# Routing of three batches moved from the feed-forward into the attention loop of the next batch

## The edit

A class `Routing` holds the steps of one batch's bias, norm, logits, choice, rank and sending. For batches 0 to 2 these steps stand in the lists of the next batch's second, third and fourth pairs of heads: bias, statistics and norm in the first of them, turns, logits, softmax and choice in the second, rank, slots and the sends in the third. `x_stage` holds the normed rows and is what is sent. In the feed-forward only batch 3 is routed, and its steps lie between the chunks of shared tiles 0 to 3; the padding rows are written before the last sends are waited for; a shared tile's projection down is issued one chunk later, and tiles 4 to 7 are turned one tile ahead. The routed weights' first pieces are loaded at the start of the feed-forward instead of during the attention. At the end each tile of returned rows has a buffer of its own (over the routed weights), so that all eight reads are issued at once.

The core of the diff:

```diff
-SCALAR_LAG = {"x": 0, "q": 2.0, ...
+SCALAR_LAG = {"norm": 0, "keep": 0, "row": 2.0, "softmax": 0, "x": 0, "q": 2.0, ...
+VECTOR_LAG = {"stats": 0, "moments": 0, "row": 3.0, "logit": 2.0, "shift": 0, "pick": 0, "rank": 2.0, "slots": 0, ...
+def routing_steps(steps, route):
...
+    if route == 1:
+        for k in range(4):
+            insert(22.5 + 3 * k, dict(kind="stats", k=k))
+        insert(34.5, dict(kind="moments"))
+        for k in range(4):
+            insert(49.5 + 3 * k, dict(kind="norm", k=k))
+        for t in range(2):
+            insert(66.25 + 6 * t, dict(kind="keep", t=t))
+    if route == 2:
+        for at, bank, t, c in ((6.5, 1, 0, 0), (12.5, 3, 0, 1), (36.5, 2, 1, 0), (38.5, 3, 1, 1)):
+            insert(at, dict(kind="row", t=t, c=c, bank=bank, banks=1, frees=("a_low", 2 * t + c + 1)))
+        for t, (at, bank) in enumerate(((17.5, 3), (42.5, 1))):
+            insert(at, dict(kind="logit", t=t, bank=bank, banks=1, frees=("a_read", t + 1)))
+        insert(46.5, dict(kind="shift"))
+        insert(49.5, dict(kind="softmax"))
+        for part in range(4):
+            insert(53.5 + 5 * part, dict(kind="pick", part=part))
+    if route == 3:
+        insert(6.5, dict(kind="rank", bank=1, banks=1, frees=("a_placed", 1)))
+        insert(12.5, dict(kind="slots"))
+class Routing:
...
+    def wait(self, engine, name, b, i):
+        wait_alone(engine, self.passed, self.sems[name], b * self.per[name] + i)
+    def link(self, dve, b, k, made):
+        made.then_inc(self.sems["a_link"], 1)
+        self.wait(dve, "a_link", b, k)
+    def logits(self, pe, b, t, bank):
...
+        for i in range(self.TT):
+            for c in range(self.DC):
+                for x in range(2):
+                    made = pe.matmul(dst[:, i, :], self.tokT[x][:, c, i * P:(i + 1) * P], self.router2[:, c, :],
+                                     start=c == 0 and x == 0, stop=c == self.DC - 1 and x == 1)
+    def send(self, pool, b, choice, k, rows):
+        pool.indirect_dma_start(self.x_disp[:], bass.IndirectOffsetOnAxis(ap=self.slot_index[:, choice, k:k + 1], axis=0),
+                                rows[:, k, :], None).then_inc(self.sems["a_sent"], 16)
@@ TensorE, attention (ScalarE and VectorE alike) @@
+                    with pe.Fori(1, ROUTES + 1) as g:
+                        run(g, STEPS)
                     with pe.Fori(0, B - 1) as b:
-                        with pe.Fori(1, PAIRS - 1) as g:
+                        with pe.Fori(ROUTES + 1, PAIRS - 1) as g:
                             run(b * PAIRS + g, STEPS)
                         run(b * PAIRS + PAIRS - 1, LAST_STEPS, b + 1)
                         run(b * PAIRS + PAIRS, STEPS)
+                        for k in range(ROUTES):
+                            run(b * PAIRS + PAIRS + 1 + k, ROUTE_STEPS[k], route=b)
@@ GpSimd, attention @@
+                        if part == 1:
+                            bias_of(n, route, 0)
                         divide(n, 0, 0)
+                        if part == 1:
+                            bias_of(n, route, 2)
...
                         divide(n, 0, 1)
+                        if part == 3:
+                            send_half(route, 0, 0)
...
                         divide(n, 1, 0)
+                        if part == 3:
+                            send_half(route, 0, TB // 2)
...
                         divide(n, 1, 1)
+                        if part == 3:
+                            send_half(route, 1, 0)
...
+                        if part == 3:
+                            send_half(route, 1, TB // 2)
@@ TensorE, feed-forward: logits(0) to logits(7), four ranks and shared(0) to shared(3) become @@
+                front("T", 0)
+                chunk(0, 0)
+                chunk(0, 1)
+                front("F", 6)
+                chunk(0, 2)
                 logits(6)
                 front("F", 7)
                 logits(7)
+                front("T", 1)
+                chunk(1, 0)
+                chunk(1, 1)
+                front("T", 2)
+                chunk(1, 2)
+                chunk(2, 0)
+                rt.rank(pe, LAST, rankB)
+                chunk(2, 1)
                 front("T", 3)
+                chunk(2, 2)
+                chunk(3, 0)
+                chunk(3, 1)
+                chunk(3, 2)
+                project_down(EARLY - 1, SC - 1)
@@ SyncE, feed-forward @@
                 sp.wait_ge(tabled, 1)
-                for b in range(BATCHES):
-                    sp.wait_ge(disp_sent[b], 16 * 2 * NB)
                 sp.wait_ge(pads_set, 3)
...
                 sp.wait_ge(pads_in, (E + 1) * 16)
+                sp.wait_ge(sent, (LAST + 1) * rt.per["a_sent"])
...
-                load_y(0)
-                load_y(1)
                 for j in range(TILES):
-                    if j + 2 < TILES:
-                        load_y(j + 2)
+                    sp.dma_start(yb[j], rows[:, j * TT:(j + 1) * TT, :]).then_inc(yb_in[j], 16)
```

More of the change, by code:

```diff
@@ L56 @@
 TURN_BUFFERS = 3
-SCALAR_LAG = {"x": 0, "q": 2.0, "k": 2.0, "v": 2.0, "score": 4.0, "turn": 1.5, "unit_end": 0.5}
-VECTOR_LAG = {"x": 0, "q": 3.0, "k": 3.0, "v": 3.0, "o": 2.0, "score": 1.0, "inverse": 5.0, "turn": 2.5, "unit_end": 1.5}
+SCALAR_LAG = {"norm": 0, "keep": 0, "row": 2.0, "softmax": 0, "x": 0, "q": 2.0, "k": 2.0, "v": 2.0, "score": 4.0, "turn": 1.5, "unit_end": 0.5}
+VECTOR_LAG = {"stats": 0, "moments": 0, "row": 3.0, "logit": 2.0, "shift": 0, "pick": 0, "rank": 2.0, "slots": 0, "x": 0, "q": 3.0, "k": 3.0, "v": 3.0, "o": 2.0, "score": 1.0, "inverse": 5.0, "turn": 2.5, "unit_end": 1.5}
 def first_column(s):
@@ L137, in attention_schedule @@
             s["full"] = k + count["output_added"]
+    if route:
+        routing_steps(steps, route)
     last = {}
@@ L151, in attention_schedule, with insert @@
     return steps, count
+def routing_steps(steps, route):
+    def insert(at, s):
+        k = next(k for k, x in enumerate(steps) if x["place"] >= at)
+        assert "bank" not in s or any("frees" in x and x["bank"] <= s["bank"] < x["bank"] + x["banks"] for x in steps[k:])
+        steps.insert(k, dict(s, place=at))
+    if route == 1:
[18 more added lines that the diff above has]
+        insert(12.5, dict(kind="slots"))
 def engine_order(steps, lag):
@@ L182, in layer @@
     FIRST_STEPS, _ = attention_schedule(first=True)
+    ROUTE_STEPS = [attention_schedule(route=k)[0] for k in (1, 2, 3)]
+    ROUTES = len(ROUTE_STEPS)
     SLOTS, ROWS, TURNS, UNITS, PROJ, OUTS = (
@@ L418, in loads, with load_stream, rest_of_batch @@
                         load_qk(sp, 1, after)
[L420 to L428, removed]
+                    def load_stream(b):
+                        rows = slice(b * TB, (b + 1) * TB) if isinstance(b, int) else bass.ds(b * TB, TB)
+                        sp.dma_start(stream[:, rows, 0:D], query[bass.ds(b, 1)].rearrange("o (t p) d -> p (o t) d", p=P)
+                                     ).then_inc(stream_in, 16)
+                    def rest_of_batch(b):
+                        with sp.Fori(ROUTES + 1, PAIRS) as g:
                             loads(b * PAIRS + g, g, (g + 1) % PAIRS)
                         loads(b * PAIRS + PAIRS, 0, 1)
[L431 to L436, removed]
+                        load_stream(b + 1)
+                        with sp.Fori(1, ROUTES + 1) as g:
+                            loads(b * PAIRS + PAIRS + g, g, g + 1)
+                    loads(0, 0, 1)
+                    load_stream(0)
+                    with sp.Fori(1, ROUTES + 1) as g:
+                        loads(g, g, g + 1)
+                    sp.wait_ge(xt_full, at("xt_full", 0, DC))
+                    load_x(sp, 1)
+                    with sp.Fori(0, B - 2) as b:
+                        rest_of_batch(b)
+                        wait_alone(sp, passed, xt_full, at("xt_full", b + 1, DC))
+                        wait_alone(sp, passed, rt.sems["a_sent"], (b + 1) * rt.per["a_sent"])
+                        load_x(sp, b + 2)
+                    rest_of_batch(B - 2)
+                    with sp.Fori(ROUTES + 1, PAIRS) as g:
                         loads(g + (B - 1) * PAIRS, g, (g + 1) % PAIRS)
@@ L538, in run @@
                                 made.then_inc(pv_done, 1)
+                            elif kind == "row":
+                                rt.turn(pe, route, s["t"], s["c"], slot)
+                            elif kind == "logit":
+                                rt.logits(pe, route, s["t"], slot)
+                            elif kind == "rank":
+                                rt.rank(pe, route, slot)
                     run(0, BEFORE, 0)
@@ L555, in _, with run @@
                 def _(act):
-                    def run(n, steps, batch=None):
+                    def run(n, steps, batch=None, route=None):
                         for kind, s in engine_order(steps, SCALAR_LAG):
@@ L592, in run @@
                                                ).then_inc(unit_high, 1)
```

(253 more changed lines are left out.)

614 lines of the change are left out of this document (302 added, 312 removed).

## The computation

```python
def reference(query, w_q, ..., w_o, b_o, W_router, We_gate, We_up, We_down, Ws_gate, Ws_up, Ws_down):
    x = layernorm(query + attention(query))              # (4, 1024, 256); 16 heads of 128, causal
    shared = silu(x @ Ws_gate) * (x @ Ws_up) @ Ws_down   # 352 hidden columns
    scores = softmax(x @ W_router)                       # 8 experts
    vals, idx = top_k(scores, 2)
    h = silu(einsum('td,edh->eth', x, We_gate)) * einsum('td,edh->eth', x, We_up)   # 176 hidden columns
    y_all = einsum('eth,ehd->etd', h, We_down)
    routed = sum over the two chosen experts of vals * y_all
    return layernorm(x + routed + shared)
```

## Where the time went without the edit

| what | before |
|---|---|
| median of 3 runs, us | 2364.07 (2363.46 to 2367.29) |
| profiled execution: its own time, us | 2360.95 |
| its span in the trace, us | 2358.9 |
| busy share of TensorE (matmul) | 92% |
| busy share of VectorE, ScalarE, GpSimd | 69%, 55%, 37% |
| mean granted TensorE clock | 0.955 |

### Profiler output for the unedited kernel

The page is one execution under the profiler, slowest core; times in us unless marked ns, Lnnn a source line. Parts: engine busy times, 40 slices in busy tenths (PEclk is TensorE's granted clock), DMA queues, the critical chain, the costliest instruction groups (busy, mean ns, idle before and its releaser), DMA issues. The chain is left out here.

```text
span 2358.9 us, 47155 instructions
## 1 busy us (share of the span) xinstructions
PE 2178.9 (92%) x13613; PEld 1958.9 (83%) x13613; DVE 1631.6 (69%) x4544; ACT 1286.0 (55%) x2770; POOL 861.3 (37%) x1040
## 2 busy tenths in 40 slices
PE   7999999999999999999999999999999876549984
PEld 6899899888999988889888988999999765439974
DVE  5777777777777777777777777777777744425555
ACT  4565555555555565555555555556565434326633
POOL 3333333233333333333333323333333356534434
PEclk9999999999999999999999999999999967669997
DMA  4000000010000000100000010000000012134334
GB/s 140 19 18 18 19 21 18 19 55 20 18 18 22 18 18 19 55 19 18 18 18 18 23 41 23 19 22 18 18 18 13 6 39 65 56 101 123 122 108 134
DMA packets 96458, 91.58 MB, mean 39 GB/s; under 512 B 7528, under 2 KB 87928, under 8 KB 96344
## 3 DMA queue, kind: packets, MB, share of 16 engines
q1 hardware_dynamic: 89864, 72.40, 10.4%
q0 software_dynamic: 6480, 17.77, 2.0%
HBM read 66.07 MB, written 24.07 MB: 38 GB/s over the span
## 5 line engine op out<-in xcount | busy, mean ns | idle before, releaser
L707 POOL TENSOR_SCALAR probs<-probs,inverse 128x128 f32<-128x128 f32 (+7 forms) x512 | 383.8, 751 | 825.9 <-DVE inverse L650 825.5
L579 ACT ACTIVATE probs<-banks,shift 128x128 f32<-128x128 f32 (+7 forms) x512 | 379.7, 742 | 255.4 <-DVE shift L644 250.9
L585 ACT ACTIVATE probsT_high<-turnP 128x512 fp32r<-128x512 f32 (+2 forms) x640 | 323.4, 532 | 180.6 <-PE turnP L523 171.4
L654 DVE TENSOR_TENSOR probsT_low<-turnP,probsT_high 128x512 fp32r<-128x512 f32 (+2 forms) x640 | 375.2, 603 | 20.8 <-ACT probsT_high L585 14.4
L523 PE MATMUL turnP<-ident,probs 128*128 128x128 f32 x2304 | 339.7, 272 | 0.0
L641 DVE TENSOR_REDUCE row_max<-banks 128x1 f32<-128x128 f32 (+6 forms) x448 | 307.1, 686 | 0.0
L523 PEld LDWEIGHTS turnP<-ident,probs 128*128 128x128 f32 x2304 | 276.2, 141 | 30.9 <-issue 0.2
L445 PE MATMUL unitP<-probsT_high,v_low 128*128 128x512 f32 (+2 forms) x640 | 252.4, 394 | 4.6 <-DVE probsT_low L654 3.8
L513 PE MATMUL banks<-kT_high,qT_high 128*128 128x512 f32 (+2 forms) x768 | 234.8, 360 | 6.7 <-issue 3.6
L445 PE MATMUL unitP<-probsT_low,v_high 128*128 128x512 f32 (+2 forms) x640 | 231.1, 361 | 0.0
L445 PE MATMUL unitP<-probsT_high,v_high 128*128 128x512 f32 (+2 forms) x640 | 230.6, 360 | 0.0
(11 more groups left out here) (217 smaller groups left out, 5287.1 us busy)
## 6 DMA issues: line engine op xcount, KB each, us to landing
x_stage<-x_disp SPq DMA_DIRECT2D x71, 129.0 KB
raw_wqk<-in_L_attn_w_q SPq DMA_DIRECT2D x66, 128.0 KB, 2.1
raw_wqk<-in_L_attn_w_k SPq DMA_DIRECT2D x66, 128.0 KB, 2.2
raw_wv<-in_L_attn_w_v SPq DMA_DIRECT2D x33, 256.0 KB, 2.6
raw_wo<-in_L_attn_w_o SPq DMA_DIRECT2D x32, 256.0 KB, 2.7
raw_ffn<-y_rows SPq DMA_DIRECT2D x8, 1024.0 KB, 5.9
x_stage<-in_L_attn_query SPq DMA_DIRECT2D x4, 1024.0 KB, 7.9
stream<-in_L_attn_query SPq DMA_DIRECT2D x4, 1024.0 KB, 5.7
```

The costliest lines, as they stand in the source:

```text
L579: act.activation(probs[quad][:, i, 0:keys], slot[:, at0:at0 + keys], ACT.Exp, bias=shift[:, row:row + 1], scale=SCALE, accum_out=row_sum[: ...
L585: act.activation(high, source, ACT.Copy).then_inc(turn_high, 1)
L654: dve.tensor_tensor(low, source, high.bitcast(F32), ALU.subtract).then_inc(turn_low_done, 1)
L707: pool.tensor_scalar(r, r, inverse[:, row:row + 1], 1.0, ALU.mult, ALU.mult).then_inc(divided, 1)
```

## Measured

The kernel now needs 4.2% less time.

| what | before | after |
|---|---|---|
| median, us | 2363.77 (4 runs, 2361.17 to 2367.29) | 2264.77 (4 runs, 2262.44 to 2269.05) |
| span of the profiled execution, us | 2358.9 | 2260.7 |
| attention, start to its last matmul | 1876.6 | 1918.1 |
| front: from there to the first routed row on TensorE | 221.3 | 104.3 |
| routed rows: from there to the first turn of tile 4 | 158.5 | 158.4 |

The ratio is 0.9582 (95% interval 0.957 to 0.9594): 99 us faster. The stages are read from TensorE's timeline. The attention grew by 41.5 us, the front lost 117.0 and the end 22.6.

What follows compares the result with a forecast made beforehand. TensorE was taken to bound the attention, but not the stages behind it, where it idles at a lower clock. The terms -103 + 45 - 12 = -70 gave 2294; the forecast was 2296 us, between 2262 and 2338.

Steps and rivals of the forecast that it cites:

- 103 us less in the front: Between the attention and the first routed row, a front of 221 us was to become 118, saving 103.
- 45 more in the attention: In the attention, routing three batches was to add 37 us of TensorE work and 8 for late steps: 45.
- 12 less in the end: In the end, 2256 to 2359 us, turns ahead of time and returned rows requested at once were to save perhaps 12.
- 12.5 us of TensorE work for each batch: In the attention, each batch adds 32 logit matmuls, 16 turns and 9 rank matmuls: 6.7 + 3.9 + 1.9 us.
- 8 for late steps in all three: In the attention, steps that come late on VectorE or GpSimd were to add 8 us over three batches.
- The strongest way to a slower kernel: VectorE's small-step chains and GpSimd's sends stall nine routing pairs 20 us each: 180 against 115 saved, about 2430; slower 0.08.
- 83 us of TensorE work: In the front, TensorE's busy time of about 115 us loses 32 for logits and turns, leaving some 83.
- 35 of waits: In the front, 35 us were kept for waits for weights, routing and sends.
- the sends would fall beside the shared tiles: In the front, the last batch's 16 sends, 1.26 us apart, run beside the shared tiles instead of behind all matmuls.
- the padding would leave the path: In the front, the padding writes between last send and first load, 16 us between them, go ahead of the sends.
- the first shared tile would no longer wait for a norm: At the front's start, the first shared tile no longer waits for a norm; the idle before was 13.85 us.
- turns made ahead: In the end, turns ahead of time, together with all returned rows requested at once, save perhaps 12 us.

## Afterwards

### Why the prediction held, and which terms were mis-sized

The prediction gave 2296 us (2262 to 2338); measured were 2264.8, near the low end of its range: 99 us less where its sum has 70. It summed three terms: 103 us less in the front (from the attention's last matmul to the first routed row on TensorE), 45 more in the attention, 12 less in the end (from the first turn of shared tile 4 on). The signs and the order of the terms held; the front and the end were sized too small, the end for a cause that was in part wrong, and the attention's sum came out right with parts that were not.

**What made the kernel faster.** Two things of nearly equal net size. Moving the routing of batches 0 to 2 into the next batch's attention, with every order behind the attention left as before, took 2316.1 us against 2363.3 for the kernel before, measured beside it: 47 us. In it the front went from 221 to 136 us, 85 less, the attention took back about half of that, and the end was 4.5 us shorter. The new orders of what stays behind bring the other 51, given the move (they were not run without it): putting back the old order of the front alone cost 17.5 us, the padding after the sends 10.5, the old order of the end 19.0, two reads of returned rows at a time instead of eight 1.0.

**The attention pays for what it takes in: the sum held, its parts did not.** The prediction added 12.5 us of TensorE work for each batch and 8 for late steps in all three, 45 together, because TensorE had no idle time there. The profiled attention became 41.5 us longer, and 42 to 48 in the other runs, whose attention is the same. But the price of 12.5 was read in the old front. In the attention the logits follow one another at 0.11 us, not 0.21, and the added matmuls of a batch take 6.1 us: 3.6 for 32 logits, 1.5 for 16 turns (transposes, four of them in 0.36 to 0.40), 1.0 for nine ranks:

```profile
605.46 0.26 PE L344 MATMUL banks<-a_router,a_tokT_high 128*128 128x16 f32 x1
605.57 0.26 PE L344 MATMUL banks<-a_router,a_tokT_low 128*128 128x16 f32 x1
...
666.16 0.30 PE L395 MATMUL banks<-a_hot,a_upper 128*128 128x72 f32 x1
666.30 1.03 PE L397 MATMUL banks<-a_hot,a_ones 128*128 128x64 f32 x8
667.19 0.42 PE L798 MATMUL banks<-kT_high,qT_high 128*128 128x384 f32 x1
```

By the four pairs of heads that hold the first batch's routing, 15.0 us are added, and in 10.6 of them TensorE is busy. So 8.9 us are not the added matmuls: 4.4 are waits, and 4.5 are more busy time of the attention's own matmuls. In that stands a fall of the granted clock to 0.50 after a wait of 2.02 us in the pair with the ranks; by the pair's mean clock of 0.97 over 62.0 us it is worth an estimated 1.9 us. The prediction had 2.7 us for a batch's late steps. It took the added work for twice its size and the rest for a third, and it is luck that the two add up to 45.

The first pitch, 0.11 us, stands in a stretch with a granted clock of 1.00, 2.4 GHz. In the old front TensorE had stood idle for 13.85 us before its first matmul and waited again and again; from 1890 to 1905, where the logits priced at 0.21 us ran, the granted clock was 0.50, 1.2 GHz, and the pitch was double. The Trainium skill, "TensorE: Matmul & The Clock Gate", section "What's actually happening", states two levels of this clock, half and full; the two pitches agree with that. So the same matmuls were cheaper in the busy stage than where they came from.

**The strongest way to a slower kernel did not come.** It had the nine pairs with routing stalled by 20 us each, by VectorE's chain of small dependent steps and GpSimd's sends. The four pairs that hold a batch's routing grew by 2.0, 8.3, 5.1 and 2.7 us over a plain pair's 56.87, and TensorE's waits from 60 us to the attention's end went from 15.6 to 29.9 us. No pair came near 20 us.

**The front, 103 predicted, 117 measured.** The prediction left 83 us of TensorE work and 35 of waits; the trace has 73 and 31. The 83 was a busy time of 115 us less 32 for logits and turns; by the windows of the two fronts 112.8 us became 73.2, so 39.6 left; the ranks, which leave too, had not been counted (27 more matmuls, 5.7 us at the prediction's 0.21). The order does not touch this part: with the move alone and all old orders TensorE was busy there for 73.5 of 136 us, and idle for 62. The prediction was right that the sends would fall beside the shared tiles and that the padding would leave the path: with the old front order the wait ahead of the first routed row was 28.6 us in place of 9.9, and with the padding behind the sends it was 21.4. That the first shared tile would no longer wait for a norm held too: its turn waits 1.06 us in place of 13.85, though a wait of 6.91 us for its low part, behind VectorE's weight splits, now follows. What the prediction did not see is what still ends the front. The last batch's slots were ready at 1985.1, but GpSimd began to send at 1995.1, since its weight splits stood ahead in its queue and waited for ScalarE:

```profile
1989.20 4.58 POOL L1286 TENSOR_TENSOR w_routed<-raw_shared,w_routed 88x2048 fp32r<-88x2048 f32 x1 [5.37 <-ACT w_routed L1280]
...
1995.14 1.12 POOL L430 DMA_INDIRECT x_disp<-x_stage,a_slot_index  x1 [0.29 <-POOL x_stage L421]
```

That the splits hold the sends back is read from the trace alone; no run moved the splits.

**The end, 12 predicted, 22.6 measured: the step that failed.** The prediction put this gain on turns made ahead and on all returned rows asked for at once. The reads brought nothing that can be told from noise (1.0 us when two at a time were put back, with GpSimd's sums of them one tile ahead as before). The order did: with the old order of the end alone put back, the end went from 80 to 99 us. Before the change ScalarE's final norm stood between the two steps of a shared chunk (one of three groups of hidden columns of a tile), and waited there for GpSimd:

```profile
2284.08 0.38 DVE L1505 BATCH_NORM_AGGREGATE moments<-stats 128x2 f32<-128x6 f32 x4
2284.55 0.20 POOL L1547 TENSOR_SCALAR neg_mean<-moments 128x4 f32<-128x4 f32 x1 [13.17 <-DVE moments L1505]
...
2285.09 1.04 POOL L1550 TENSOR_TENSOR rstd<-spread,minus_half 128x4 f32<-128x4 f32 x1
...
2286.44 2.07 ACT L1292 ACTIVATE x_stage<-stream,offset,rstd 128x256 f32<-128x256 f32 x4 [5.25 <-POOL offset L1552]
2288.42 0.61 ACT L1211 ACTIVATE hid_high<-hidden 128x512 fp32r<-128x512 f32 x1
...
2289.07 0.69 DVE L1410 TENSOR_TENSOR hid_low<-hidden,hid_high 128x512 fp32r<-128x512 f32 x1 [4.61 <-ACT hid_high L1211]
...
2289.81 0.58 PE L1040 MATMUL yP<-shared_down_high,hid_low 128*128 128x256 f32 x1 [3.67 <-DVE hid_low L1410]
```

This excerpt of the kernel before is one chunk: statistics, GpSimd's factor, ScalarE's norm, and only then the high part of the hidden values, their low part (a float32 value is multiplied as these two), and the projection, for which TensorE waits 3.67 us. The hidden values had been ready since 2282.7. Over the last 109 us TensorE waited 15.4 us for such low parts; in the last 86 us after the change it waited 2.2 (the first line is before, the second after; engine, what waited, on what: us in total, times, longest):

```profile
PE yP L1040 <- DVE hid_low L1410: 15.4, 4, 5.5
...
PE yP L1354 <- DVE hid_low L1650: 2.2, 1, 2.2
```

With the old order put back alone TensorE waited 13.0 us for them again, and its matmuls in the end took 64.6 us at a granted clock of 0.81 in place of 56.9 at 0.91. The wait stands in the trace of the kernel before, and the prediction's sum gave it no term. How the 19 us divide between the norms' place, the turns ahead and the projections one chunk later was not run.

### What to carry to other kernels

Work that waits on small chains in a sparse stage can be moved under a full one. It costs the full stage more than its own engine time, here 15.0 us a batch for 6.1 us of added matmuls, and still 42 to 48 us in all against 85 saved. Price the added work at the full stage's own pitch, and give the waits and disturbance beside it a term of their own. Then read the sparse stage again for what ends it: half of the net gain here came from new orders of the front, the padding and the end, where fewer matmuls wait behind them. Take the waits view of each stage engine by engine and give every wait over a few microseconds a term of its own in the sum.

### What was not expected of the hardware

The same 128x16 logit matmuls follow one another at 0.11 us inside the attention and at 0.21 in the old front, so the price read in the stage with a low granted clock (0.50) was twice too high for the stage at 1.00.

In each of the three batches that are routed inside the attention TensorE waited 2.0 us in the pair with the ranks, and shortly after it the granted clock was 0.50 (windows 657 to 659, 1134.5 to 1136.5 and 1612.5 to 1614.5), while the stretch from 200 to 900 us as a whole shows 1.00.

Putting two reads at a time back while GpSimd's sums stayed two tiles ahead made the end 16 us longer than with its sums one tile ahead (113.9 against 97.9): how far ahead an engine's program runs and how many reads are on the way have to be chosen together.
